# Chunked first loads, and a last norm of two fused operations a block

### What does this kernel compute?

```python
edge_features  = _ln(_attn(lin_q(x), lin_k(x), lin_v(x), adj.T) + x, norm1_g, norm1_b)
node_updates   = _attn(lin_q(x), lin_k(edge_features), lin_v(edge_features), adj)
node_features  = _ln(x + node_updates, norm2_g, norm2_b)
h   = gelu(node_features @ w1.T + b1)                    # 512 -> 2048
out = _ln(node_features + h @ w2.T + b2, norm3_g, norm3_b)
result = _layernorm(x + out)                              # no gain, no shift
```

### What was edited?

First, the source of group 0 and the value weights are each loaded as four chunks of 128 rows, in turns, each with its own semaphore; ScalarE and VectorE split source chunk `c` and weight chunk `c` in turns, and the first value projection waits for one chunk at a time.

Second, in the feed-forward pass the first norm with its gain, shift and x is done as `(t - mean) * gain` and then `that * rstd + (x + shift)`, two fused operations of VectorE a block; GpSimd adds the shift to x beforehand. x comes in one transfer of four blocks a group, to the buffer that held raw weights, and the gain row moves to the buffer that held turned blocks. The norm's work takes steps 1 to 6 of a group where it took steps 2 to 12. In the last group `finish` goes block by block, with one inverse spread a block and norm, all large operations on VectorE.

```diff
     def _(sp):
-        sp.dma_start(source_raw[:], source_view[0][:, :, 0:GT]).then_inc(source_in, 16)
-        weight_in(sp, 0, "v")
+        value_weights = passes[0]["wv"].rearrange("(c p) n -> p c n", p=P)
+        for c in range(C):
+            sp.dma_start(source_raw[:, c, :], source_view[0][:, c, 0:GT]).then_inc(first_source_in[c], 16)
+            sp.dma_start(weight_raw["v"][:, c, :], value_weights[:, c, :]).then_inc(first_weight_in[c], 16)
         weight_in(sp, 0, "k")
...
     def _(act):
-        act.wait_ge(source_in, 16)
         for c in range(C):
+            act.wait_ge(first_source_in[c], 16)
             nc.scalar.copy(source_hi[0][:, c, :], source_raw[:, c, :]).then_inc(source_hi_ready, 1)
+            act.wait_ge(first_weight_in[c], 16)
+            nc.scalar.copy(wh["v"][:, c, :], weight_raw["v"][:, c, :]).then_inc(weight_hi, 1)
...
-        for w in "vkq":
+        for w in "kq":
             weights_high(0, w)
...
# VectorE, in the loop over c that makes source_lo
+            weights_low(0, "v", range(c, c + 1))
-        for w in "vkq":
+        for w in "kq":
             weights_low(0, w)
...
         def values(g, parity, own, b, midway=None):
-            if b == 0:
+            if b == 0 and not starts(g):
                 pe.wait_ge(source_ready, C * g + C)
...
                 if opens(g) and b == 0:
+                    if starts(g):
+                        pe.wait_ge(source_ready, c + 1)
                     pe.wait_ge(weight_lo, 3 * C * own + c + 1)
...
# feed-forward pass
-    gain_row = weights.raw[:, 0, :]
+    gain_row = m.turned[:, 0].rearrange("p c t -> p (c t)")
+    x_tile = weights.raw
-    x_tile = m.turned[:].rearrange("p i c t -> p i (c t)")
+    LAST_MOMENTS = ((0, 0), (0, 1), (1, 0), (0, 2), (1, 1), (0, 3), (1, 2), (1, 3))
...
+                wait(sp, topped, GB * (g - 1))
+                sp.dma_start(x_tile[:], x_view[:, bass.ds((g - 1) * GB, GB), :]).then_inc(x_in, 16)
...
# GpSimd, finish
+            pool.wait_ge(x_in, 16 * NG)
+            for b in range(GB):
+                nc.gpsimd.tensor_tensor(x_tile[:, b, :], x_tile[:, b, :], shift_row[:], ALU.add).then_inc(x_shifted, 1)
+            for n, (norm, b) in enumerate(LAST_MOMENTS):
+                pool.wait_ge(moments_ready, 2 * GB * g + n + 1)
+                nc.gpsimd.tensor_scalar(spread[:, b:b + 1], moments[:, b, 1:2], EPS, None, ALU.add).then_inc(spread_ready, 1)
+                pool.wait_ge(spread_ready, 2 * g + n + 1)
+                nc.gpsimd.tensor_tensor(rstd[:, b:b + 1], spread[:, b:b + 1], half[:, b:b + 1], ALU.pow).then_inc(rstd_ready, 1)
...
# GpSimd, body: for each block of group g - 1
-                    nc.gpsimd.tensor_tensor(tokens[:, b, :], tokens[:, b, :], gain_row, ALU.mult).then_inc(gained, 1)
-                    nc.gpsimd.tensor_tensor(tokens[:, b, :], tokens[:, b, :], shift_row[:], ALU.add).then_inc(shifted, 1)
-                    nc.gpsimd.tensor_tensor(tokens[:, b, :], tokens[:, b, :], x_tile[:, b % 2, :], ALU.add).then_inc(topped, 1)
+                    nc.gpsimd.tensor_tensor(x_tile[:, b, :], x_tile[:, b, :], shift_row[:], ALU.add).then_inc(x_shifted, 1)
...
# VectorE
+        def spread_by_gain(g, b):
+            nc.vector.scalar_tensor_tensor(tokens[:, b, :], tokens[:, b, :], moments[:, b, 0:1], gain_row,
+                                           ALU.subtract, ALU.mult).then_inc(gained, 1)
+        def top(g, b):
+            dve.wait_ge(x_shifted, GB * g + b + 1)
+            nc.vector.scalar_tensor_tensor(tokens[:, b, :], tokens[:, b, :], rstd[:, b:b + 1], x_tile[:, b, :],
+                                           ALU.mult, ALU.add).then_inc(topped, 1)
+        def normalise(b):
+            nc.vector.tensor_scalar(tokens[:, b, :], tokens[:, b, :], moments[:, b, 0:1], rstd[:, b:b + 1],
+                                    ALU.subtract, ALU.mult).then_inc(centred, 1)
...
+            def second(b):
+                dve.wait_ge(rstd_ready, 2 * g + count[0, b] + 1)
+                dve.wait_ge(gained, GB * g + b + 1)
+                top(g, b)
+                dve.wait_ge(topped, GB * g + b + 1)
+                last_moments(1, b)
+            def third(b):
+                dve.wait_ge(rstd_ready, 2 * g + count[1, b] + 1)
+                normalise(b)
             for b in range(GB):
                 nc.vector.tensor_tensor(tokens[:, b, :], down_bank[b][:], tokens[:, b, :], ALU.add).then_inc(summed, 1)
+                last_moments(0, b)
+                spread_by_gain(g, b)
+                if b >= 1:
+                    second(b - 1)
+                if b >= 2:
+                    third(b - 2)
+            second(GB - 1)
+            third(GB - 2)
+            third(GB - 1)
...
# VectorE, body: step c at which group g - 1 is worked
-                if 2 <= c < 2 + GB: first moments, block c - 2;  c == 6: centre;  c == 10: second moments;  c == 12: centre
+                c == 1: first moments;  c == 2: spread_by_gain;  c == 3: top;  c == 4: second moments;  c == 6: normalise
```

More of the change, by code:

```diff
@@ L315, in attention_passes @@
     weight_hi, weight_lo = sem("weight_hi"), sem("weight_lo")
+    first_source_in, first_weight_in = ([sem(f"first_{w}_in{c}") for c in range(C)] for w in ("source", "weight"))
     zeroed, sp_steps = sem("zeroed"), sem("sp_steps")
@@ L485, in _ @@
     def _(act):
-        act.wait_ge(source_in, 16)
         for c in range(C):
+            act.wait_ge(first_source_in[c], 16)
             nc.scalar.copy(source_hi[0][:, c, :], source_raw[:, c, :]).then_inc(source_hi_ready, 1)
+            act.wait_ge(first_weight_in[c], 16)
+            nc.scalar.copy(wh["v"][:, c, :], weight_raw["v"][:, c, :]).then_inc(weight_hi, 1)
         def weights_high(n, w):
-            act.wait_ge(weights_in[w], 16 * n + 16)
+            act.wait_ge(weights_in[w], 16 * n + (0 if w == "v" else 16))
             for c in range(C):
                 nc.scalar.copy(wh[w][:, c, :], weight_raw[w][:, c, :]).then_inc(weight_hi, 1)
-        for w in "vkq":
+        for w in "kq":
             weights_high(0, w)
@@ L541, in split_source @@
             if chunks[0] == 0:
-                act.wait_ge(source_in, 16 * g + 32)
+                act.wait_ge(source_in, 16 * g + 16)
             for c in chunks:
@@ L714, in _, with weights_low @@
         nc.vector.memset(k_lo[0:HD, 1, :].bitcast(F32), 0.0).then_inc(zeroed, 1)
-        def weights_low(n, w):
-            for c in range(C):
+        def weights_low(n, w, chunks=range(C)):
+            for c in chunks:
                 dve.wait_ge(weight_hi, C * (3 * n + "vkq".index(w)) + c + 1)
@@ L1016, in feed_forward_pass @@
     source_in, source_hi_ready, source_ready = m.source_in, m.source_hi_ready, m.source_ready
-    x_in = [sem("x_in0"), sem("x_in1")]
+    x_in, x_shifted = sem("x_in"), sem("x_shifted")
     before = 2 * NG
@@ L1023, in feed_forward_pass @@
     spread_ready, rstd_ready, centred = sem("spread_ready"), sem("rstd_ready"), sem("centred")
-    gained, shifted, topped = sem("gained"), sem("shifted"), sem("topped")
-    odd_step = sem("odd_step")
+    gained, topped = sem("gained"), sem("topped")
     node_rows_in, bias_joined, scaled = sem("node_rows_in"), sem("bias_joined"), sem("scaled")
@@ L1066, in body @@
                 sp.wait_ge(weights.ready, len(weights.pieces))
+                for stores in m.turned_out:
+                    sp.wait_ge(stores, 32 * before)
                 for tile, data in ((gain_row, row(gain)), (shift_row[:], row(shift))):
@@ L1071, in body @@
             if not starts(g):
[L1072 to L1086, removed]
+                wait(sp, topped, GB * (g - 1))
+                sp.dma_start(x_tile[:], x_view[:, bass.ds((g - 1) * GB, GB), :]).then_inc(x_in, 16)
                 if ends(g):
                     for b in range(GB):
-                        sp.wait_ge(centred, 2 * GB * (g - 1) + GB + b + 1)
+                        sp.wait_ge(centred, GB * (g - 1) + b + 1)
                         sp.dma_start(out_view[:, (g - 1) * GB + b, :], tokens[:, b, :]).then_inc(last_stored, 16)
                     return
-                wait(sp, centred, 2 * GB * g)
+                wait(sp, centred, GB * g)
                 sp.dma_start(out_view[:, bass.ds((g - 1) * GB, GB), :], tokens[:]).then_inc(stored, 16)
@@ L1130, in body @@
                     if c == SPLIT:
-                        act.wait_ge(source_in, 16 * (before + g) + 32)
+                        act.wait_ge(source_in, 16 * (before + g) + 16)
                     nc.scalar.copy(source_hi[1 - parity][:, c - SPLIT, :], source_raw[:, c - SPLIT, :]).then_inc(source_hi_ready, 1)
@@ L1149, in finish @@
             g = NG - 1
[L1150 to L1160, removed]
-                nc.gpsimd.tensor_tensor(tokens[:, b, :], tokens[:, b, :], gain_row, ALU.mult).then_inc(gained, 1)
-                pool.wait_ge(gained, step)
-                nc.gpsimd.tensor_tensor(tokens[:, b, :], tokens[:, b, :], shift_row[:], ALU.add).then_inc(shifted, 1)
```

(52 more changed lines are left out.)

### What does the profiler show before the change?

How to read it: one execution, slowest core, us unless ns; L and a number is a source line. 1 busy time by engine, 2 the same in 40 slices (tenths; PEclk the granted TensorE clock), 3 DMA queues, 4 the chain that set the end, 5 groups by cost and what they waited for, 6 DMA issues and landing times.

```text
span 2961.0 us, 55170 instructions
## 1 busy us (share of the span) xinstructions
PE 2870.9 (97%) x17920; PEld 2400.4 (81%) x17920; DVE 1761.4 (59%) x5914; ACT 1549.1 (52%) x4138; POOL 1289.6 (44%) x1227
## 2 busy tenths in 40 slices
PE   8999999999999999999979999999999999999996
PEld 7888887888788888888868888888888888888885
DVE  7888888888888888888863332233332323333334
ACT  6777777777787877887854222222222222222221
POOL 3443534344365554546512344344343334434334
PEclk9999999999999999999989999999999999999998
DMA  6544444444566666657663011111101111110111
GB/s 197 120 112 126 117 110 116 117 123 111 147 154 162 171 170 156 166 150 176 168 155 121 22 43 58 50 57 57 57 9 55 53 53 57 57 41 22 57 36 64
DMA packets 488664, 295.44 MB, mean 100 GB/s; under 512 B 279584, under 2 KB 410784, under 8 KB 488480
## 3 DMA queue, kind: packets, MB, share of 16 engines
q1 hardware_dynamic: 488480, 293.49, 37.3%
HBM read 159.21 MB, written 67.11 MB: 76 GB/s over the span
## 4 chain that ended last, share of the span: by engine, by line
PE 81%; DVE 8%; issue 5%; ACT 4%; POOL 1%; DMA 1%; DVEq 0%; SPq 0%; ACTq 0%; POOLq 0%
PE proj L871 25%; PE proj L1335 23%; PE score L1349 12%; PE proj L1349 12%; PE score L920 5%; PE att_out L855 4%; ACT att_probs L521 2%; PE att_turn L837 2%; DVE normed L698 2%; DVE att_p_lo L769 1%; ACT turned L480 1%; DVE att_q_lo L749 1%; DVE att_stats L703 1%; DVE att_k_lo L744 1%; ACT att_p_hi L528 1%
## 5 line engine op out<-in xcount | busy, mean ns | idle before, releaser
L1279 DVE TENSOR_TENSOR hidden_lo<-hidden,hidden_hi 128x512 fp32r<-128x512 f32 x256 | 201.4, 787 | 943.1 <-ACT hidden_hi L1114 943.1
L1121 ACT ACTIVATE hidden<-proj,ffn_bias 128x512 f32<-128x512 f32 x256 | 176.6, 690 | 996.7 <-PE proj L1335 996.7
L521 ACT ACTIVATE att_probs<-att_probs,att_minus_max 128x128 f32<-128x128 f32 x1024 | 397.1, 390 | 154.7 <-DVE att_minus_max L760 154.7
L101 POOL TENSOR_TENSOR pool_scratch<-pool_scratch 128x1 f32<-128x1 f32 x144 | 38.0, 264 | 703.2 <-DVE ffn_moments L1223 402.6
L769 DVE TENSOR_TENSOR att_p_lo<-att_probs,att_p_hi 128x512 f16<-128x512 f32 x256 | 231.2, 942 | 149.2 <-ACT att_p_hi L528 149.2
L760 DVE CUSTOM_DVE_ANT_0 att_probs<-score,att_mask 128x128 f32<-128x128 f32 x1024 | 226.4, 285 | 19.2 <-PE score L920 10.7
L871 PE MATMUL proj<-weight_v_hi,source_hi 128*128 128x512 f32 x512 | 215.5, 421 | 13.7 <-DVE weight_v_lo L719 11.0
L480 ACT ACTIVATE turned<-att_turn,att_shift,att_gain 128x128 f32<-128x128 f32 x512 | 192.9, 458 | 65.6 <-PE att_turn L837 65.6
L637 POOL TENSOR_TENSOR source_lo<-source_raw,source_hi 128x512 fp32r<-128x512 f32 x128 | 163.1, 1296 | 129.6 <-ACT source_hi L544 129.6
L871 PE MATMUL proj<-source_hi,weight_k_hi 128*128 128x512 f32 x512 | 203.5, 397 | 2.3 <-DVE weight_k_lo L719 2.3
L871 PE MATMUL proj<-source_lo,weight_k_hi 128*128 128x512 f32 x512 | 203.0, 396 | 0.0
(11 more groups left out here) (157 smaller groups left out, 8520.9 us busy)
## 6 DMA issues: line engine op xcount, KB each, us to landing
att_tokens<-in_x SPq DMA_DIRECT2D x128, 256.0 KB, 3.1
source_raw<-in_x_t SPq DMA_DIRECT2D x16, 1024.0 KB, 5.5
edges_t<-turned SPq DMA_DIRECT2D x64, 256.0 KB, 2.5
source_raw<-edges_t SPq DMA_DIRECT2D x16, 1024.0 KB, 5.6
att_query_raw<-in_x_t SPq DMA_DIRECT2D x16, 1024.0 KB, 6.8
nodes_t<-turned SPq DMA_DIRECT2D x64, 256.0 KB, 2.8
source_raw<-nodes_t SPq DMA_DIRECT2D x16, 1024.0 KB, 7.5
normed<-nodes SPq DMA_DIRECT2D x16, 1024.0 KB, 5.6
```

What stands on the lines that cost most here:

```text
L521: nc.scalar.activation(probs[:, j, :], probs[:, j, :], ACT.Exp, bias=minus_max[:, j:j + 1], scale=-1.0, accum_out=row_sum[:, side, j:j + 1 ...
L1121: nc.scalar.activation(hidden[:, c % 2, :], up_bank[c % 2][:], ACT.Gelu, bias=bias_1[:, c:c + 1]).then_inc(activated, 1)
L1279: nc.vector.tensor_tensor(hidden_lo[:, c % 2, :], hidden[:, c % 2, :], hidden_hi[:, c % 2, :].bitcast(F32), ALU.subtract).then_inc(hidden_ ...
```

### What were the times without the change?

| | |
|---|---|
| time, median of 3 | 2962.13 us |
| profiled execution: its own time | 2963.18 us |
| profiled execution: span | 2961.0 us |
| TensorE busy | 2870.9 us (97%) |
| VectorE busy | 1761.4 us (59%) |
| ScalarE busy | 1549.1 us (52%) |
| GpSimd busy | 1289.6 us (44%) |
| mean granted clock of TensorE | 0.989 of full speed |

### Did it help?

About level: a run takes 0.38% less time than it did.

The kernel after the change takes 2951.24 us (median of 7 runs, 2947.16 to 2952.46) against 2961.92 us for the kernel before in the same series. The ratio is 0.9962, 95% interval 0.9951 to 0.9973: it is faster by 0.38%, some 11 us.

A forecast was written before the change was run, and what follows sets the result against it. The prediction took TensorE to bound the kernel nearly throughout, so only the two ends could gain: 7.6 us at the end plus 2.7 at the start, 10.3 off 2962.1, gives 2951.8; predicted 2952 us, range 2948.5 to 2956.

The forecast's parts named there:

- The end: After TensorE's last matmuls: four blocks' norms as a VectorE chain, 17.6 us plus 1.0 for the last inverse spread, end 7.6 us earlier.
- The shift of x is ready long before: Last group: x and its shift are ready long before, since the previous group's norm ends earlier and frees the tokens buffer.
- The store stays as long: After the last normalisation: the store behind VectorE's end takes as long as before, so no gain there.
- The start: Up to the first key projection: chunked loads gain 2.7 us, not 4, since the keys need their weights' low parts at 15.4.
- The middle: Feed-forward stretch: four moments in one step, about 4 us of VectorE within a 5.4 us step, so nothing should stall.
- the feared loss: Feed-forward groups: bunched norm work holds back hidden values' low parts 1.5 us in each of 15, giving back 22 us: 2974 us.

### Why was the prediction right, and where it was off?

The forecast was 2952 us (2948.5 to 2956), 10.3 us less than before; measured were 2951.24 us, 10.7 less, and a ratio of 0.9962 (0.9951 to 0.9973). That the sum comes so close is in part luck: 0.4 us too much at the start stands against 0.7 us that the forecast did not have, in the store.

**Main cause.** The time comes mainly from the last group, behind TensorE's last matmuls, where nothing overlaps it. From its first sum to its last normalisation it took 26.25 us and takes 18.44, and the tail behind the normalisation fell from 3.19 to 2.51. With the norm changed alone the kernel was 8.6 us faster (ratio 0.9971, 0.9961 to 0.9982), all of it in that stretch and tail. By the rows of both traces the stretch is shorter because all its large operations are VectorE's, with inputs prepared earlier and all inverse spreads but the last hidden: before, VectorE's operations beside GpSimd's long ones were 5.9 us longer than alone, and VectorE waited 2.7 us for inverse spreads, tokens and x, where it now waits 0.75.

**The end: 7.6 us forecast, 7.8 measured.** The forecast added up VectorE's operations from rows, 4.4 us a block and 1.0 us for the last inverse spread, in all 18.6 us; the trace has 18.44, with 4.35 us from one block's sum to the next and a wait of 0.75 for the last inverse spread. The sum was right. It did not say why the old stretch was so long, and the runs do: GpSimd's long operations ran beside VectorE's, whose plain operations took 1.63 to 1.74 us instead of 0.69. With each block's two fused operations replaced by three plain ones (subtract and scale, times the gain, plus the shifted x), in the old order of phases over all four blocks but all on VectorE, the stretch was 18.16 us, or 21.19 with the store against 20.95 for the whole change; with four of these operations given to GpSimd the stretch was 20.35. So neither the fusion nor the order block by block is needed for the gain. The plain operations block by block took 20.16 us: the fusion is worth 1.7 us in that order, and that order itself costs 2.0, of which its earlier stores give back 0.5. Taking four long operations from GpSimd is shown to be worth 2.2 us; before there were six. The rest of the difference, 26.25 to 20.35 us, goes with what was not run apart: x gets its shift before the end, so that four additions are gone, each block has its own inverse spread, and no tokens or x come late. For the whole difference of 8.1 us, 26.25 to 18.16, there is an account by rows, to within about 1 us, and no run: VectorE's operations were 5.9 us longer in sum than the same ones alone, and it waited 2.7 us (1.48 and 0.61 for inverse spreads, 0.39 for tokens, 0.23 for x); against that, the kernel with all on VectorE in phases gives it eight gains and additions where it had six gains, shifts and additions.

**The shift of x is ready long before: right, and necessary.** With the norm's work put back to its old steps in every group, the rest of the change kept, the stretch was 25.40 us and the kernel took 2957.07 us, against 2959.88 before in the same series (ratio 0.9992, 0.9983 to 1.0002), since GpSimd was still preparing the last group's tokens and x when VectorE needed its first inverse spread.

**The store stays as long: wrong by 0.7 us.** The blocks' stores are issued from 2938.7 on instead of all four from 2956.5 on, and 2.51 us instead of 3.19 follow the last normalisation.

**The start: 2.7 us forecast, 2.3 measured.** The forecast had the value projection done near 14.5 us, and the low parts of the key weights, at 15.4, as the bound, which from 18.31 would be 2.9 us and not 2.7. With the loads changed alone it was so: the first key projection started at 15.64, 2.67 us earlier than before, after waiting 0.93 for those parts. With the whole change they were done at 15.77, but the projection itself lasted until 16.02: the second weight chunk came 1.21 us late, and TensorE's matmuls, without a wait since 8.78, followed each other at 0.43 us until 13.65 and at 0.23 from 13.93 on; with the loads alone they were at 0.23 from 11.33 on. The mis-sized term is the end of the value projection, 16.0 in place of 14.5 us. In the six profiled kernels with chunked loads the first key projection started between 15.40 and 16.47 us, so single executions gain 1.8 to 2.9 us here. By timing, the loads alone gave 2 us, with an interval that reaches zero (0.9983 to 1.0001); the ratio of the whole change, 0.9962, lies about as far below that of the norm alone, 0.9971, again with intervals that overlap. That the start's gain survives to the end is likely, not shown.

The granted clock reads 1.00 in every window of 2 us from 4 to 18 us, so the profile's clock row does not explain the two spacings. The Trainium skill, "TensorE: Matmul & The Clock Gate", section "What's actually happening", has an idle TensorE at 1.2 GHz and a busy one at 2.4; the nearly halved spacing agrees with that.

**The middle: no stall forecast, none seen.** From 2020 to 2920 us TensorE is busy 900 of 900 us, so the norm's work, bunched in fewer steps of a group, held back no hidden values, and the feared loss of 1.5 us in each of 15 groups, 22 us, did not come. In the two profiled executions the middle is also 1.3 us shorter. The kernels that share the chunked loads reached the last group's first sum anywhere from 2925.2 to 2930.4 us, and the two with whole loads at 2931.0 and 2931.6, so that 1.3 is within the spread of single executions and has no cause assigned.

### What carries over to other kernels?

In a tail that nothing overlaps, add up one engine's operations before sharing them out: two engines that slow each other can be slower together than one alone, so compare the same operation's duration with and without the neighbour in the trace. A short tail also needs its inputs prepared earlier, and moving work forward where the bottleneck engine has other work to do costs nothing as long as its waits stay at zero. For a chunked load, look for the next operand in the same queue: here TensorE began 5.3 us earlier, but the keys' weights, ready at 15.77 us, left 2.5 us at most to be gained in this execution.

### What did the runs show of the hardware?

- A plain VectorE operation with two inputs from SBUF took 0.69 us alone and 1.63 to 1.75 us beside GpSimd's operations of the same size, which went from 1.26 to 1.6 or 1.7; in the same stretch the statistics, with one input, stayed at 0.69 beside a GpSimd operation, and a sum with one of its two inputs from PSUM at 0.67. The Trainium skill, "SBUF — State Buffer", section "Who interferes with whom", says: "A DVE instruction with two SBUF inputs contends with a GpSimd instruction that reads SBUF". The trace agrees.
- One tensor input does not always protect an operation: two subtractions with scaling took 2.88 us beside GpSimd's operations and 0.97 without long ones of GpSimd.
- The two engines ran in turns. In the kernel before and in the one with four operations given to GpSimd, each slowed gain, shift or addition on VectorE ended 0.54 or 0.55 us after the GpSimd operation that had begun before it, and the next GpSimd operation 1.12 or 1.13 us after that: one of each in 1.67 us, where VectorE alone does two in 1.20. So sharing this work is slower than not sharing it.
- GpSimd suffered as well: its one-column addition for the inverse spread took 0.77 to 0.79 us when it began beside a fused VectorE operation, 0.42 beside a normalisation, and 0.22 beside a sum that reads one operand from PSUM.
- The same plain operation on VectorE was spaced 0.60 us when it followed independent ones and 0.72 us when it waited for its own input from the one before.
